# Three small SBUF tensors moved behind the large ones, so that every matmul operand begins at a multiple of 1 KB

## The edit

The three small tensors `bias` (64 bytes in a partition), `ids` (64 bytes) and `eye` (512 bytes), which lay behind `raw1`, move to the end of SBUF, behind a filler tensor that keeps them clear of the first stage's tensors. `a_in` and `b_in` move behind `h_rows`. The sizes of all other tensors are multiples of 1 KB in a partition. Before, all that was allocated behind the small ones began 640 bytes past such a multiple: `x0_hi` to `x1_lo`, `a_rep`, `b_rows`, `h_rows`, `yc_hi`, `yc_lo`, `w_hi3`, `w_lo3`, `T`, `y_in`, `xa`, `raw2`, `raw3`, `k_raw2` to `k_raw4`. `w_hi` 0 to 2, `w_lo` 0 to 2, `raw0` and `raw1` began at a multiple, and stay where they are. The instructions and their waits are not altered.

```diff
         raw = [sb(f"raw{i}", [P, UE], F32) for i in range(2)]
-        bias = sb("bias", [P, KT], F32)
-        ids = sb("ids", [1, 2 * NB], I32)
-        eye = sb("eye", [P, P], F32)
...
             v5 = sb("v5", [P, 2, 2, UK, SH], F32, early)
-            a_in = sb("a_in", [P, KT, RANK], F32, early)
             a_rep = [sb(f"a_rep{i}", [P, UK, REP, 2 * RANK], F32R, early) for i in range(2)]
-            b_in = sb("b_in", [P, CW], F32, early)
             b_rows = [sb(f"b_rows{i}", [P, CW], F32R, early) for i in range(2)]
             h_rows = [sb(f"h_rows{i}", [P, S], F32R, early) for i in range(2)]
+            b_in = sb("b_in", [P, CW], F32, early)
+            a_in = sb("a_in", [P, KT, RANK], F32, early)
...
         k_raw = [*raw[:2], k_raw2, k_raw3, k_raw4]
+        sb("behind", [P, 2 * S + CW + KT * RANK], F32)
+        eye = sb("eye", [P, P], F32)
+        bias = sb("bias", [P, KT], F32)
+        ids = sb("ids", [1, 2 * NB], I32)
```

## What the kernel has to compute

```python
# x: (8, 512, 2048) fp32; base_weight (2048, 2048); 32 LoRA pairs of rank 16; weight (8, 2048, 2048)
def _L0(x, ids, base_weight, base_bias, lora_A, lora_B):
    h = jnp.einsum('bsd,brd->bsr', x, lora_A[ids])
    return jnp.einsum('bsd,od->bso', x, base_weight) + base_bias + jnp.einsum('bsr,bor->bso', h, lora_B[ids])

def _L1(x, weight, ids):
    return jnp.einsum('bsi,boi->bso', x, weight[ids])

x = x + _L0(x, itok_B_6_15, ...)
x = x + _L1(x, L1_cond_weight, itok_B_3_7)
```

## The kernel as it stood

| | |
|---|---|
| time, median of 3 | 2666.66 us (2663.86 to 2666.85) |
| the profiled execution | 2668.98 us, span 2667.3 us |
| PE (matmul) busy | 2605.4 us, 98% of the span, 11,136 matmuls |
| PEld (weight load) busy | 2102.4 us, 79% |
| VectorE / ScalarE / GpSimd busy | 1684.2 / 1042.5 / 138.3 us |
| mean granted TensorE clock | 0.992 |
| DMA | 634.13 MB, mean 238 GB/s |
| matmuls from 2568 to 2663 us | 233 ns from start to start, except 227 ns in 2569 to 2574, 2591 to 2597, 2614 to 2619, 2636 to 2641 and from 2658 on |

### Profiler output for the unedited kernel

How to read it: one execution, slowest core, us unless ns; L and a number is a source line. 1 busy time by engine, 2 the same in 40 slices (tenths; PEclk the granted TensorE clock), 3 DMA queues, 4 the chain that set the end, 5 groups by cost and what they waited for, 6 DMA issues and landing times.

```text
span 2667.3 us, 26771 instructions
## 1 busy us (share of the span) xinstructions
PE 2605.4 (98%) x11136; PEld 2102.4 (79%) x11136; DVE 1684.2 (63%) x942; ACT 1042.5 (39%) x687; POOL 138.3 (5%) x117
## 2 busy tenths in 40 slices
PE   8979989999999999999999999999999999999999
PEld 6767867788877788777887888888888888888887
DVE  5456566455655555555647777767767776776774
ACT  4323224432234332343224454454535445454542
POOL 0000000000000000000000100101010000101000
PEclk9989989999999999999999999999999999999999
DMA  8586796556665566746576885959678595967854
GB/s 308 189 317 263 295 349 242 211 185 236 230 247 187 201 227 235 257 170 220 197 248 249 250 290 173 347 158 291 226 222 287 171 345 162 288 226 222 289 171 129
DMA packets 138875, 634.13 MB, mean 238 GB/s; under 512 B 13956, under 2 KB 31492, under 8 KB 82692
## 3 DMA queue, kind: packets, MB, share of 16 engines
q1 hardware_dynamic: 112624, 571.58, 58.6%
q0 software_dynamic: 23680, 44.05, 9.3%
q10 hardware_dynamic: 2452, 16.79, 1.5%
HBM read 523.31 MB, written 109.05 MB: 237 GB/s over the span
## 4 chain that ended last, share of the span: by engine, by line
PE 90%; DMA 5%; DVE 2%; ACT 2%; issue 1%; SPq 0%; POOL 0%; ACTq 0%; POOLq 0%; DVEq 0%
PE ps L1249 16%; PE ps L1252 16%; PE ps L1251 16%; PE ps L1157 14%; PE ps L1158 14%; PE ps L1159 14%; DMA raw<-in_x_units 1%; DMA w_made<-raw 1%; ACT w_hi L696 1%; PE ps L1167 1%; DMA raw<-in_base_units 1%; DMA b_in<-in_lora_b_rows 1%; DVE w_lo L889 1%; PE ps L1111 1%; PE ps L1112 1%
## 5 line engine op out<-in xcount | busy, mean ns | idle before, releaser
L1157 PE MATMUL ps<-x_hi,w_hi 128*128 128x512 f32 x1776 | 706.7, 398 | 37.1 <-DVE u L975 12.4
L1249 PE MATMUL ps<-w_hi,yc_hi 128*128 128x512 f32 x1792 | 705.4, 394 | 1.3 <-ACT c L862 1.3
L1252 PE MATMUL ps<-w_hi,yc_lo 128*128 128x512 f32 x1792 | 705.5, 394 | 0.0
L1251 PE MATMUL ps<-w_lo,yc_hi 128*128 128x512 f32 x1792 | 705.3, 394 | 0.0
L1158 PE MATMUL ps<-x_lo,w_hi 128*128 128x512 f32 x1776 | 704.7, 397 | 0.0
L1159 PE MATMUL ps<-x_hi,w_lo 128*128 128x512 f32 x1776 | 704.4, 397 | 0.0
L889 DVE TENSOR_TENSOR w_lo<-raw,w_hi 128x2048 fp32r<-128x2048 f32 x143 | 330.5, 2312 | 459.4 <-ACT w_hi L696 459.2
L696 ACT CAST w_hi<-raw 128x2048 fp32r<-128x2048 f32 x143 | 272.7, 1908 | 703.4 <-PE ps L1159 413.3
L1157 PEld LDWEIGHTS ps<-x_hi,w_hi 128*128 128x128 f32 x1776 | 337.2, 190 | 123.1 <-issue 21.3
L1249 PEld LDWEIGHTS ps<-w_hi,yc_hi 128*128 128x128 f32 x1792 | 336.4, 188 | 80.4 <-issue 1.7
L1159 PEld LDWEIGHTS ps<-x_hi,w_lo 128*128 128x128 f32 x1776 | 336.9, 190 | 79.3
(11 more groups left out here) (72 smaller groups left out, 1416.3 us busy)
## 6 DMA issues: line engine op xcount, KB each, us to landing
k_raw<-in_weight_units SPq DMA_DIRECT2D x76, 1024.0 KB, 7.2
raw<-in_base_units SPq DMA_DIRECT2D x71, 1024.0 KB, 6.5
raw<-in_x_units SPq DMA_DIRECT2D x64, 1024.0 KB, 6.0
raw<-w_made SPq DMA_DIRECT2D x56, 1024.0 KB, 6.6
y_in<-y_parts SPq DMA_DIRECT2D x112, 512.0 KB, 6.5
raw<-in_weight_units SPq DMA_DIRECT2D x52, 1024.0 KB, 7.5
xa<-in_x_units SPq DMA_DIRECT2D x39, 1024.0 KB, 6.9
T<-in_weight_units SPq DMA_DIRECT2D x32, 1024.0 KB, 10.8
```

Of the source, the lines that this page charges most:

```text
L1157: nc.tensor.matmul(bank, wh[:, r, o], xh[:, r, :], start=first, stop=False, skip_group_check=True)
L1249: nc.tensor.matmul(bank, yh[:, k, s], kh[:, r, :], start=(starts and r == 0), stop=False, skip_group_check=True)
L1251: nc.tensor.matmul(bank, yh[:, k, s], kl[:, r, :], start=False, stop=False, skip_group_check=True)
L1252: mm = nc.tensor.matmul(bank, yl[:, k, s], kh[:, r, :], start=False, stop=(stops and r == UK - 1), skip_group_check=True)
```

## Expected

TensorE was taken to bound the kernel, its chain of waits 90% PE. From 2667 us, 63 us of shorter matmul intervals come off and 2 us of waits come back: 2606 us, range 2598 to 2669.

## Timing with the edit

The edit saved 1.7% of the run time.

| | before | after |
|---|---|---|
| time, median | 2665.26 us (4 runs, 2663.06 to 2666.85) | 2619.85 us (4 runs, 2617.04 to 2622.26) |
| ratio | | 0.9826, 95% interval 0.9814 to 0.9838 |
| span of the profiled execution | 2667.3 us | 2615.4 us |
| mean granted TensorE clock | 0.992 | 0.992 |

What follows compares the result with a forecast made beforehand.

Steps and rivals of the forecast that it cites:

- the number of matmuls times their interval: Whole kernel: TensorE sets the end, so time is close to 11,136 matmuls times the interval between their starts.
- the two operands' places count against each other: Both stages: equal offsets of stationary and moving operand are fast, unequal ones cost 6.6 ns a matmul.
- three readings: Second stage's faster w_hi3/w_lo3 unit: offsets equal (2606 us), +0 slow as such (2676 us), or buffer's place (2667 us).
- The rival that a multiple of 1 KB is the slow place: All matmuls: +0 is slow, both operands at +640 fast; 1,344 matmuls lose 6.6 ns each, 2676 us; slower given 0.13.
- The other rival: Second stage: w_hi3 is fast for lying far up near yc, not for its offset; 2667 us; same given 0.21.
- equal is fast: Both stages: operands at equal offsets run fast, unequal costs 6.6 ns; after the change all are at +0.
- what comes back as waits: Where TensorE now outruns a buffer, perhaps 2 us return as waits.
- The other term, 63 us of shorter intervals: Both stages: 9,792 matmuls not yet fast save about 6.4 ns each, 63 us.

## Afterwards

### Why the prediction was right

The main cause of the measured gain is the interval between matmul starts. Before, it was 232.4 ns in the first stage and 233.1 to 233.5 ns in three of four units of the second, and 227.3 ns in the fourth, all at the full granted clock; after, it is 226.8 ns everywhere. The kernel has 11,136 matmuls nearly end to end, so 6 ns on most of them set its time. What cost them is that the moving and the stationary operand began 640 bytes apart, which is 128 more than a multiple of 256: with 128 bytes of filler put into the kernel before and nothing else changed, the distance is 768 bytes and the time 2617.88 us, against 2619.85 us for the change.

Point by point:

- That the time is the number of matmuls times their interval held: the spans of the two profiled executions differ by 51.9 us. Intervals without a wait save 5.6 ns x 5,640 = 32 us in the first stage and 6.6 ns x 4,032 = 27 us in the second, 59 us in all; the rest of this sum is the waits, below.
- That the two operands' places count against each other, and not each by itself, was read from one odd buffer out of four, and held. It was one of three readings that fitted the trace before (the rivals below are the others), and no run had parted them yet. With all operands moved on by 640 bytes together, so that none kept its place, the kernel took 2615.55 us, against 2619.85 us for the change. The rival that a multiple of 1 KB is the slow place (2676 us) falls with the change, which puts every operand there by the count of the allocation and is 45 us faster. The other rival, that the fourth buffer was fast for lying high in SBUF next to its partner, falls with the change itself: the first stage pairs low w with high x and now runs at 226.8 ns.
- What the prediction didn't know is the period. It said "equal is fast". The kernel before with a filler of 128 bytes, operands 768 bytes apart, took 2617.88 us, the whole gain. So equal modulo 256 bytes is enough. This also explains why the column blocks of a stationary operand, 512 bytes apart, were all alike before (232.2 to 232.7 ns in the first stage).
- The sum came out too large: 61 us were forecast, 45 us measured between the medians, 52 us between the two profiled executions. The mis-sized term is what comes back as waits: 2 us were put down, and the traces show 7. Intervals above 260 ns hold 68.9 us beyond a plain interval before and 73.5 us after in the first stage, 1.5 and 4.1 us in the second; in the first stage some 12 us of each are matmuls at the half granted clock. 59 less 7 is the 52 us of the spans. The other two kernels with all operands level show the same rise, 10 us with everything 640 bytes further on and 6 us with the filler. The waits view after has the first stage's largest, on `u`, at

```profile
PE ps L1158 <- DVE u L976: 15.3, 2, 9.6
...
PE ps L1250 <- ACT c L863: 3.2, 1, 3.2
```

  where before these were 12.4 and 1.3 us. That TensorE now stands ahead of the others sooner is the likely reason, but no single wait is shown to carry it: with the filler, the wait on `u` was 12.3 us, as before. The other term, 63 us of shorter intervals, was 4 us too large, mostly because the first stage had 5.6 ns to give and not 6.4. The rest, 52 against 45 us, is the spread of single executions: the profiled one of before took 2668.98 us, above the four that were timed (2663.06 to 2666.85 us), and that of after 2617.04 us, the lowest of its four.
- The range had to reach to no change, because the trace before had every high buffer also at +640 bytes and couldn't tell place from distance. The chances were less good than the mechanism: 0.66 stood on a gain of more than 2%, and the measured 1.7% falls just short of it, in the part that was given 0.21. The 2606 us forecast, 2.3%, was not far enough from that line for 0.66.

Why a distance should cost at all isn't shown. In the second stage it acted through the weights of the next matmul as well as through those of the matmul itself: with `yc_lo`, one of the two stationary operands, moved by 128 bytes, the interval in which it was loaded took 232.3 ns and the one in which it was used 234.4 ns, against 226.7 ns for the one with neither. In the first stage of that same kernel units with the same offsets took 229.0 ns a matmul at one time and 233.4 ns at another, so the matmuls that went before count too. The Trainium skill, "TensorE: Matmul & The Clock Gate", section "Step-by-step: what each phase is for", says that TensorE has two separate SBUF read ports and that loading the next weights takes no read bandwidth from the running matmul. The 232.3 ns show that it matters which weights are loaded meanwhile, where the operands aren't level; whether it is read bandwidth that is lost, no run here shows.

### What to carry to other kernels

When matmuls with a weight load each run back to back at the full granted clock, read the interval between their starts by buffer; if it has two values with a period of the buffers, compare the start addresses of stationary and moving operand modulo 256 bytes. Small tensors (a bias of 64 bytes, ids of 64, an identity of 512) between the large ones are what sets them apart; a filler that makes up the next multiple of 256 bytes is enough, and moving them behind does the same. Bring all operands level and not only the pair that looks slow: with 128 bytes between the high and the low parts, even units with level operands were slowed after a matmul whose operands lay elsewhere. The gain is what the interval gives, here 6 ns of 233, less what comes back as waits.

### What the runs showed of the hardware

- fp32r matmuls, 128 x 128 stationary and 128 x 512 moving, each with its weight load, from start to start at the full granted clock: 226.7 ns with all operands level modulo 256 bytes; with the moving one 64 bytes further on 229.6 to 229.8 ns (seen in the second stage only); with 128 bytes 232.3 to 233.5 ns; with 192 bytes 233.2 ns (seen in the first stage only).
- Over the distances tried the cost goes by the difference modulo 256. -640 and +640 bytes are both 128 and cost 6.6 and 5.6 ns; -192 and +64 are both 64 and cost 3 ns; +192 costs 6.5 ns; 256 and 768 bytes cost nothing that lasts (at most 0.6 ns).
- Where a kernel mixes distances, the interval isn't set by a matmul's own operands alone. With `x1_lo` alone off by 128 bytes, units alike in buffers and offsets took 229.0, 231.0 or 233.4 ns a matmul; level units took 226.9 ns, and 231.2 ns after a matmul of `h_rows` with `b_rows`, which lay 128 bytes further on.
- VectorE and ScalarE show nothing of the kind at these shapes: the subtraction took 2288 ns on `T` and the cast 1907 and 1912 ns, with `T` beginning 640 bytes off the level of `w_hi` and level with it.
